# High and low parts of the queries made by GpSimd instead of by VectorE, at the fourth head and at the next group's first

**Trace summary.** How to read it: one execution, slowest core, us unless ns; L and a number is a source line. 1 busy time by engine, 2 the same in 40 slices (tenths; PEclk the granted TensorE clock), 3 DMA queues, 4 the chain that set the end, 5 groups by cost and what they waited for, 6 DMA issues and landing times. The chain is left out here.

```text
span 1096.9 us, 27055 instructions
## 1 busy us (share of the span) xinstructions
PE 1081.5 (99%) x7448; PEld 968.1 (88%) x7448; DVE 837.3 (76%) x1736; ACT 757.8 (69%) x1741; POOL 630.8 (58%) x726
## 2 busy tenths in 40 slices
PE   8999999999989999999999999999999999999998
PEld 6788888888879999999999999999999997888886
DVE  6798888888658888888888888888888875555555
ACT  5477777777569999999898999899998891000000
POOL 0699999999746857576666666665756650000000
PEclk9999999999999999999999999999999999999999
DMA  7467333443568888979798888888888834644612
GB/s 247 158 195 211 124 118 122 129 138 96 164 234 287 293 295 279 310 261 324 258 314 261 305 274 299 268 302 276 299 285 281 299 117 139 188 116 115 171 58 76
DMA packets 198138, 238.20 MB, mean 217 GB/s; under 512 B 18387, under 2 KB 162259, under 8 KB 196692
## 3 DMA queue, kind: packets, MB, share of 16 engines
q1 hardware_dynamic: 177218, 170.27, 48.3%
q0 software_dynamic: 18432, 67.12, 17.7%
q10 hardware_dynamic: 2450, 0.37, 0.2%
HBM read 197.84 MB, written 39.85 MB: 217 GB/s over the span
## 5 line engine op out<-in xcount | busy, mean ns | idle before, releaser
L781 PE MATMUL outT<-pT,v_raw 128*128 128x128 f32 x2048 | 270.6, 275 | 0.3 <-ACT o_out L825 0.3
L912 DVE CUSTOM_DVE_ANT_0 score<-scores,mask 128x544 f32<-128x544 f32 x256 | 184.3, 720 | 89.5 <-PE scores L755 78.9
L781 PEld LDWEIGHTS outT<-pT,v_raw 128*128 128x128 f32 x2048 | 248.8, 192 | 0.7 <-ACT o_out L825 0.5
L899 DVE TENSOR_TENSOR lo_area<-k_raw,hi_area 128x544 fp32r<-128x544 f32 x253 | 230.0, 909 | 11.1 <-POOL hi_area L844 11.1
L810 ACT ACTIVATE prob<-score,low_s 128x544 f32<-128x544 f32 x256 | 192.5, 752 | 40.5 <-DVE low_s L912 39.6
L844 POOL TENSOR_SCALAR hi_area<-k_raw 128x544 fp32r<-128x544 f32 x253 | 191.2, 760 | 33.2 <-PE scores L755 18.9
L832 ACT ACTIVATE prob<-prob,rtotal 128x512 f32<-128x512 f32 x256 | 183.1, 715 | 0.0
L178 POOL DMA_INDIRECT v_raw<-in_v_c,row_now x128 | 161.8, 1264 | 36.6 <-issue 25.1
L800 ACT COPY pT<-probsT 128x512 f32<-128x512 f32 x256 | 147.7, 577 | 11.4 <-PE probsT L762 2.8
L762 PE MATMUL probsT<-ident,prob 128*128 128x128 f32 x1024 | 153.2, 272 | 0.0
L510 POOL TENSOR_TENSOR o_raw<-o_raw,v_raw 128x256 f32<-128x256 f32 x160 | 134.3, 858 | 0.3 <-ACT o_raw L459 0.3
(11 more groups left out here) (128 smaller groups left out, 2357.4 us busy)
## 6 DMA issues: line engine op xcount, KB each, us to landing
k_raw<-in_kT SPq DMA_DIRECT2D x512, 128.0 KB
kq_fresh<-o_raw SPq DMA_DIRECT2D x80, 256.0 KB, 2.3
q_raw<-kq_fresh SPq DMA_DIRECT2D x32, 512.0 KB, 5.5
heads_out<-o_out SPq DMA_DIRECT2D x32, 384.0 KB
o_raw<-heads_out SPq DMA_DIRECT2D x6, 2048.0 KB, 9.4
wo_raw<-in_w_all SPq DMA_DIRECT2D x11, 1024.0 KB, 5.3
wo_raw<-in_woT SPq DMA_DIRECT2D x8, 1024.0 KB, 11.5
k_raw<-kq_fresh SPq DMA_DIRECT2D x32, 128.0 KB
```

The costliest lines, as they stand in the source:

```text
L781: mm = nc.tensor.matmul(out, v_raw[:, par, c, hd], pT[:, w.slot(2), c * P:(c + 1) * P], start=(c == 0), stop=False)
L899: nc.vector.tensor_tensor(k_lo[:, p4, :].rearrange("p (n c) -> p n c", c=PSIZE), k_raw[:, par, :, h * PSIZE:(h + 1) * PSIZE], k_hi[:, p4, ...
L912: nc.vector.tensor_tensor_reduce(score[:, v.slot(2), :].rearrange("p (a c) -> p a c", a=2), SP_[:, v.slot(2):v.slot(2) + 2, 0:HALF], mask[ ...
```

**Old kernel.**

- median of 3 runs: 1100.66 us (1099.54 to 1100.80)
- the profiled execution, its own time: 1098.93 us
- its span: 1096.9 us
- busy over the span: TensorE, VectorE, ScalarE, GpSimd: 1081.5, 837.3, 757.8, 630.8 us
- busy from 400 to 800 us: TensorE, VectorE, ScalarE, GpSimd: 398.59, 336.41, 363.52, 258.99 us
- units in 400 to 800 us: 172
- VectorE query high part, L885, 400 to 800 us: mean: 802 ns (odd group), 407 ns (even group)
- VectorE query low part, L890, 400 to 800 us: mean: 715 ns (odd), 672 ns (even)
- granted TensorE clock: full throughout

**Task.**

```python
q = _rope(_rmsnorm(einsum('bse,de->bsd', x, Wq)), pos)      # 32 heads
k = _rope(_rmsnorm(einsum('bse,de->bsd', x, Wk)), pos)      # 8 heads
k_all = concatenate([k_cache[block_table], k], axis=1)       # 512 + 32 keys
v_all = concatenate([v_cache[block_table], v], axis=1)
scores = einsum('bqhd,bkhd->bhqk', q, k_all) * SCALE
probs = softmax(where(valid, scores, -1e+30))
o = einsum('bhqk,bkhd->bqhd', probs, v_all)
x = x + einsum('bse,de->bsd', o, Wo)
x = x + einsum('bct,bcd->bdt', x, W[condition])
```

**Modification.** The two functions that split a group's queries move from VectorE's block to GpSimd's. The high part is a multiplication by 1.0 there, issued in the step of a group's fourth head for the next group; the low part is issued in the step of the first head of the group that uses it. Before, VectorE issued them in the steps of the second and the third head of the group ahead.

```diff
         @block.gpsimd
         def _(pool):
+            def q_of(u, ahead):
+
+                g = u.j // QUAD + ahead
+                return (g // 2) % 2, slice(g % 2 * QUAD * P, (g % 2 + 1) * QUAD * P), g % 2
+
+            def split_q_hi(u, ahead):
+                par, cols, g2 = q_of(u, ahead)
+                landed = [(q_in[par], ((u.base // TRIP) + ((u.j // QUAD + ahead) // QUAD + 1)) * 16)] if g2 == 0 else []
+                waits(pool, pool_passed, landed + [(s_done, u.base + (u.j // QUAD + ahead - 1) * QUAD)])
+                nc.gpsimd.tensor_scalar(q_hi[g2][:, :], q_raw[:, par, cols], 1.0, 1.0, ALU.mult, ALU.mult).then_inc(qhi_done, 1)
+
+            def split_q_lo(u, ahead):
+                par, cols, g2 = q_of(u, ahead)
+                wait(pool, qhi_done, u.quad(ahead + 1))
+                nc.gpsimd.tensor_tensor(q_lo[g2][:, :], q_raw[:, par, cols], q_hi[g2][:, :].bitcast(F32), ALU.subtract).then_inc(qlo_done, 1)
+
             def step(u):
...
+                if u.within(UNITS - QUAD) and head(u) == QUAD - 1:
+                    split_q_hi(u, 1)
+                if u.within(UNITS) and head(u) == 0 and not (u.static() and u.n() == 0):
+                    split_q_lo(u, 0)
                 x = u.back(GATHER_LAG)
...
         @block.vector
...
-            def split_q_hi(u, ahead):
-                par, cols, g2 = q_of(u, ahead)
-                if g2 == 0:
-                    wait(dve, q_in[par], ((u.base // TRIP) + ((u.j // QUAD + ahead) // QUAD + 1)) * 16)
-                wait(dve, s_done, u.base + (u.j // QUAD + ahead - 1) * QUAD)
-                nc.vector.tensor_copy(q_hi[g2][:, :], q_raw[:, par, cols]).then_inc(qhi_done, 1)
-
-            def split_q_lo(u, ahead):
-                par, cols, g2 = q_of(u, ahead)
-                wait(dve, qhi_done, u.quad(ahead + 1))
-                nc.vector.tensor_tensor(q_lo[g2][:, :], q_raw[:, par, cols], q_hi[g2][:, :].bitcast(F32), ALU.subtract).then_inc(qlo_done, 1)
...
-                if u.within(UNITS - QUAD):
-                    if head(u) == 1:
-                        split_q_hi(u, 1)
-                    if head(u) == 2:
-                        split_q_lo(u, 1)
```

More of the change, by code:

```diff
@@ L873, in split_first_weight @@
                 nc.vector.tensor_tensor(late.w_lo[:, :], sh.wo_raw[:, 0, 0, :], late.w_hi[:, :].bitcast(F32), ALU.subtract).then_inc(first_split, 1)
-            def q_of(u, ahead):
-                g = u.j // QUAD + ahead
-                return (g // 2) % 2, slice(g % 2 * QUAD * P, (g % 2 + 1) * QUAD * P), g % 2
-            def split_q_hi(u, ahead):
-                par, cols, g2 = q_of(u, ahead)
-                if g2 == 0:
-                    wait(dve, q_in[par], ((u.base // TRIP) + ((u.j // QUAD + ahead) // QUAD + 1)) * 16)
-                wait(dve, s_done, u.base + (u.j // QUAD + ahead - 1) * QUAD)
-                nc.vector.tensor_copy(q_hi[g2][:, :], q_raw[:, par, cols]).then_inc(qhi_done, 1)
-            def split_q_lo(u, ahead):
-                par, cols, g2 = q_of(u, ahead)
-                wait(dve, qhi_done, u.quad(ahead + 1))
-                nc.vector.tensor_tensor(q_lo[g2][:, :], q_raw[:, par, cols], q_hi[g2][:, :].bitcast(F32), ALU.subtract).then_inc(qlo_done, 1)
             def step(u):
```

**After the run.** The edit cost 2.1% of the run time.

| | before | after |
|---|---|---|
| median | 1100.1 us (1098.27 to 1100.80, 4 runs) | 1122.9 us (1122.61 to 1124.98, 4 runs) |
| the profiled execution's span | 1096.9 us | 1121.1 us |
| units in 400 to 800 us | 172 | 165 |
| busy, 400 to 800 us: VectorE, GpSimd | 336.41, 258.99 us | 309.77, 337.78 us |

The change makes the kernel slower by 22.8 us, a ratio of 1.0212 (95% interval 1.0195 to 1.0229). All of it arises in the attention stage. GpSimd copies the row numbers (`row_now`) once per sequence, and the first copy of that stage starts at 316.08 us before and 316.19 after, the last at 877.20 and 900.40. In the steady part one sequence (8 units) takes 18.69 us before (from the copy at 596.12 to the one at 839.15, 13 sequences) and 19.42 after (608.73 to 861.21). The rest of this text uses these times per sequence.

A forecast was written before the change was run, and what follows sets the result against it. The prediction took TensorE, 99.6% busy in the attention stage, to bound the kernel. From 1100.7 us it added 9 for GpSimd's delay and took off 4 for VectorE's relief: about 1106 us, range 1093 to 1124.

The forecast's parts named there:

- Which way it moves, and where: Attention stage: slower at chance 0.52, through the group with gathers, where GpSimd works without a break; faster 0.30, within 0.2% 0.18.
- What the instructions cost on GpSimd: Query split on GpSimd: high part 0.76 us, low part 1.5 to 1.7 us, together 2.3 us a group.
- about 1.4 us in 9.3: VectorE, per group of four heads: the two moved instructions take about 1.4 us of the group's 9.3 us.
- The gain on VectorE: TensorE's weight-load waits for VectorE's minimum of the scores, 7.8 us over 256 units: half goes, 4 us in the sum.
- The loss through GpSimd: Group with gathers: GpSimd's key split moves about 1.8 us; 0.3 to 0.5 us reaches TensorE 31 times, 9 to 15 us.
- The point at which TensorE stops: Output banks: TensorE overwrites them some 0.3 us after ScalarE's evacuation ends, so the late minimum and exponential delay it there.

**Why the prediction was right in direction and wrong in size.**

The main cause of the measured 22.8 us is the low part of the queries on GpSimd in the steps that also hold the gathers: with that one instruction cut to one column in 28 of 32 sequences and all else as changed, the kernel took 1099.4 us against 1122.9, which is the time of before to within 0.2%. GpSimd runs there in one chain from the copy of the row numbers on, with high parts of the keys and gathers in turn, and each high part that it delivers late holds up VectorE's low part (VectorE's key split), behind it the minimum of the scores, and behind that TensorE. The same instruction in the steps without gathers costs 2.9 us.

- **Which way it moves, and where.** The prediction said slower, through GpSimd's chain over the gathers; that was right, and the run just told shows it. It gave 1106 us, a loss of 5; the measured loss is over four times that. The measured time lies inside its range, 1093 to 1124, only at the upper edge.
- **What the instructions cost on GpSimd.** It priced 0.76 us for the high part and 1.5 to 1.7 for the low part; they took 0.62 and 1.28. This was too dear and cannot explain the miss. What it took off VectorE, "about 1.4 us in 9.3", is 1.30 by the four means in the table of before; this changes nothing.
- **The gain on VectorE.** It gave half of 7.8 us, from the waits of TensorE's weight loads for the minimum. With VectorE's two parts cut short in their old places and nothing given to GpSimd the kernel took 1085.1 us, 13.3 us less. This term was too small by a factor of three. The listed waits miss most of what TensorE lost: a sequence took 18.69 us before and 18.16 in that run, in which TensorE's weight loads show no wait, and 0.53 us is some 15 us over the 28 sequences.
- **The loss through GpSimd: the step that failed.** It let "0.3 to 0.5 us of the delay" reach TensorE once per batch (once per sequence), 9 us in all. The measured burden is 1122.9 - 1085.1 = 37.8 us. The prediction followed the delay through one key split only and let it end there. In fact GpSimd stays late through the whole chain: the next two key splits on VectorE wait 1.00 and 0.98 us, and a sequence takes 19.42 us against 18.16 without stops, 1.26 us more. Of this chain's further length nearly all is passed on: when a power (an instruction on four elements a partition) of 1.04 us stood in place of the low part in every group the kernel took 1109.5 us, with one of 1.20 us 1113.3 us. The first part of the delay is partly absorbed: with the low part at 0.18 us (one column) beside the gathers a sequence took 18.36 us, with the power of 1.04 us 18.92, so 0.56 us for 0.86.
- **The point at which TensorE stops.** It named ScalarE's evacuation of the output banks. That wait did appear, but it is small, 3.9 us in the 400 us from 400 to 800; the minimum of the scores makes 17.0 us there, in two waits of about 0.4 us per sequence. The first comes from the late chain; ahead of the second stands a key split that took 1.57 us from 620.98 on, beside GpSimd's high part of the queries.
- **What was not in the sum.** GpSimd and VectorE block each other. VectorE's key split took 1.80 us when it began 0.07 us after GpSimd's subtraction (the low part of the queries), and 0.72 beside the power. From the slope between the two powers, a power as long as the low part (1.28 us) would give 1113.3 + 0.08 x 3.8 / 0.16 = about 1115 us. So of the low parts' cost some 8 us are blocking, an estimate, and the larger part is plain lateness. The trace shows one way in which blocking counts: the gather behind the subtraction took 1.42 us, behind the power 1.16, and 0.26 us in 28 sequences is 7 us. The Trainium skill, "SBUF — State Buffer", section "SBUF: two separate sides", says that GpSimd and a VectorE instruction with two SBUF inputs take turns on a shared pair of ports, and the one that starts first keeps it for its whole length. For the subtraction the trace agrees: the split that began at 612.60 ended at 614.40, 0.59 us after the subtraction's end, about its own length. For the power it does not: in that run the split ran its normal 0.72 us from 605.60 within the 1.05 us of the power from 605.54.
- **Lateness that feeds itself.** A late GpSimd releases VectorE's key split and starts its next gather at the same moment. The split is then 0.15 us ahead, and the gather takes 1.55 us instead of about 1.1, so GpSimd gets later. With both query parts put ahead of the row copy, into GpSimd's idle time, the kernel still took 1114.2 us: the parts overran that time, and all four gathers then took 1.55 to 1.61 us.

What remains open: the high parts were not tried alone. By subtraction, the two high parts, the other group's low part and the four sequences that kept all of it make 1099.4 - 1085.1 = 14.3 us, the first with the low part cut to one column beside the gathers, the second with VectorE freed and nothing on GpSimd. That is no clean price: in the steady part a sequence takes 18.36 against 18.16 us, some 5 us over 24 sequences, and two early sequences of the first kernel's profiled execution (22.2 and 19.3 us, where the second has 18.3 and 18.2) make another 5. In the longer one VectorE's key split took 3.94 us beside five GpSimd instructions without a gap, and TensorE waited 2.28 us for what followed; why that happened only there is open.

**What to carry to other kernels.**

Before work is moved to an engine with idle time, look at where that idle time lies: GpSimd was busy 65% of the stage before the change, but the steps with gathers had none left. The idle time stood in a wait for the end of a group on TensorE, and both query parts of one group put ahead of that wait gave back only 8.7 of 22.8 us, since they overran it. Price a delay along the whole chain until the next point at which the engine waits of its own, not at its first consumer. And price what is freed and what is added by separate runs: here 13.3 us of gain and 37.8 us of loss hid behind one ratio of 1.02.

**What the runs showed of the hardware.**

- Who starts first matters, down to a fraction of a microsecond. A gather on GpSimd took 1.09 to 1.13 us when it started ahead of VectorE's two-input subtraction, and 1.55 us when it started 0.14 to 0.15 us after it. VectorE's subtraction in turn took 1.23 us instead of 0.71 when the gather had 0.35 us of lead, and 0.71 when it had 0.27, so not every overlap costs.
- A two-input subtraction of 512 columns on GpSimd took 1.28 us and lengthened a VectorE subtraction that began 0.07 us after it by 1.08 us; a power of four columns took 1.04 us and lengthened it by nothing.
- A VectorE subtraction can be held through more than one GpSimd instruction: one that began 0.08 us after a multiplication on GpSimd took 3.94 us and ended 0.58 us after the last of five GpSimd instructions that followed each other without a gap. The one in the same place of a later sequence (611.27) took 1.58 us.
- That power took 1.29 us in the projection stage (computed sums of squares to the power -0.5) and 1.04 us here on constants (2.0 to the power -0.5), 1.20 us with five columns, so a filler's length has to be read in its place.
